# Second layer's scores from three float32r products instead of four float16 ones, and the first layer's maxima turned in bfloat16

## The edit

The two parts of queries and keys are float32r in both layers, in one set of buffers; the second layer's product of the two low parts is dropped, so that three products are left. The reduction of the first layer's maxima writes a small float32 tile `neg`. VectorE copies it as bfloat16 into columns 0 and 64 of `neg_max` and writes the rest, `neg` minus that copy, as bfloat16 into the columns beside them, 1 and 65. The turning multiplies this bfloat16 `neg_max` by a bfloat16 identity. The first layer's scores take the shift through `ones_r`, as before.

```diff
--- before.py
+++ after.py
@@ -7,7 +7,7 @@
 
 F32 = mybir.dt.float32
 F32R = mybir.dt.float32r
-F16 = mybir.dt.float16
+BF16 = mybir.dt.bfloat16
 ALU = mybir.AluOpType
 ACT = mybir.ActivationFunctionType
 AX = mybir.AxisListType
@@ -439,7 +439,9 @@
         den_t = sb("den_t", [P, G1, HT])
         recip_t = sb("recip_t", [P, G1, HT])
         tile_max = sb("tile_max", [P, HT, G0, 2])
-        neg_max = sb("neg_max", [P, HT, P])
+        neg = sb("neg", [P, HT, G0])
+        neg_max = sb("neg_max", [P, HT, P], BF16)
+        ident_b = sb("ident_b", [P, P], BF16)
         shift = [sb(f"shift{i}", [P, S], F32R) for i in range(2)]
         raw = [sb(f"raw_{n}", [P, TT, G1, D1]) for n in ("k", "q")]
         turned = [sb(f"turned{i}", [P, HT, G1, D1]) for i in range(2)]
@@ -448,15 +450,9 @@
         inv = [sb(f"inv{i}", [P, HT * G1]) for i in range(2)]
         high, low = {}, {}
         for i in range(2):
-            with ExitStack() as scope:
-                for n in ("k", "q"):
-                    high[0, n, i] = sb(f"{n}_high{i}", [P, S], F32R, scope)
-                    low[0, n, i] = sb(f"{n}_low{i}", [P, S], F32R, scope)
-            with ExitStack() as scope:
-                for n in ("k", "q"):
-                    high[1, n, i] = sb(f"{n}1_high{i}", [P, S], F16, scope)
-                    low[1, n, i] = sb(f"{n}1_low{i}", [P, S], F16, scope)
-            room = sb(f"operands{i}", [P, 4, S])
+            for n in ("k", "q"):
+                high[n, i] = sb(f"{n}_high{i}", [P, S], F32R)
+                low[n, i] = sb(f"{n}_low{i}", [P, S], F32R)
 
         scores = ctx.enter_context(nc.psum_tensor("scores", [P, 4, HALF], F32))
         o_acc = ctx.enter_context(nc.psum_tensor("o_acc", [P, HALF], F32))
@@ -486,6 +482,7 @@
         act_freed = sem("act_freed")
         dve_freed = sem("dve_freed")
         high_ok = sem("high_ok")
+        neg_step = sem("neg_step")
         neg_max_ok = sem("neg_max_ok")
         scores_ok = sem("scores_ok")
         exp_ok = sem("exp_ok")
@@ -665,7 +662,7 @@
                 par = e.t % 2
                 for h in range(G0):
                     r = slice(h * D0, (h + 1) * D0)
-                    mm = pe.matmul(maxima_banks(e)[:, h, :], high[0, "q", par][r, tile(half * HT + qt)], high[0, "k", par][r, tokens(n)],
+                    mm = pe.matmul(maxima_banks(e)[:, h, :], high["q", par][r, tile(half * HT + qt)], high["k", par][r, tokens(n)],
                                    start=True, stop=True)
                 mm.then_inc(work_full, 1)
 
@@ -681,7 +678,7 @@
                         wait_freed(pe, ITEM["qT", t, n])
                 if kt == KT // 2:
                     wait_freed(pe, ITEM["k" if l == 0 else "kT", t, 1])
-                kh, kl, qh, ql = high[l, "k", par], low[l, "k", par], high[l, "q", par], low[l, "q", par]
+                kh, kl, qh, ql = high["k", par], low["k", par], high["q", par], low["q", par]
                 if (t, n, kt) == (0, 0, 0):
                     wait_freed(pe, ITEM["R", 0, (1, 1, HT - 1)])
                 units = [UNIT_NO[t, n, kt, u] for u in range(UNITS_OF[t])]
@@ -692,7 +689,7 @@
                 if l == 0:
                     products = ((kh, qh), (kl, qh), (kh, ql), (None, shift[par]))
                 else:
-                    products = ((kh, qh), (kl, qh), (kh, ql), (kl, ql))
+                    products = ((kh, qh), (kl, qh), (kh, ql))
                 for i, (kk, qq) in enumerate(products):
                     for h in range(g):
                         r = slice(h * d, (h + 1) * d)
@@ -757,7 +754,7 @@
                     pe.wait_ge(neg_max_ok, 2 * turn0_no(e.t) + e.i + 1)
                     for j in range(HT):
                         for r in columns(e):
-                            mm = pe.matmul(w[r, tile(j)], neg_max[:, j, r], ident[:, :], start=True, stop=True)
+                            mm = pe.matmul(w[r, tile(j)], neg_max[:, j, r], ident_b[:, :], start=True, stop=True)
                 elif e.kind in ("kT", "qT"):
                     which = "kq".index(e.kind[0])
                     pe.wait_ge(scaled_ok, ITEM[e.kind[0] + "r", e.t, e.i].rope)
@@ -824,7 +821,7 @@
                 par = e.t % 2 if e.kind not in ("ct", "xt") else None
                 if e.kind in HIGHS:
                     act.wait_ge(work_full, e.full)
-                    act.activation(high[TURN[e.t][1], e.kind[0], par][:, tokens(e.i)], w, ACT.Copy).then_inc(high_ok, 1)
+                    act.activation(high[e.kind[0], par][:, tokens(e.i)], w, ACT.Copy).then_inc(high_ok, 1)
                 elif e.kind == "T":
                     act.wait_ge(work_full, e.full)
                     act.activation(shift[par][:, tokens(e.i)], w, ACT.Copy).then_inc(act_freed, 1)
@@ -863,7 +860,12 @@
                 dve.tensor_reduce(tile_max[:, qt, :, n:n + 1], maxima_banks(e), AX.X, ALU.max, negate=True).then_inc(dve_freed, 1)
                 if (n, qt) == (1, HT - 1):
                     dve.wait_ge(dve_freed, e.dve)
-                    dve.tensor_reduce(neg_max[:, :, 0:D0 + 1:D0], tile_max[:, :, :, :], AX.X, ALU.min).then_inc(neg_max_ok, 1)
+                    no = 2 * turn0_no(e.t) + half
+                    dve.tensor_reduce(neg[:, :, :], tile_max[:, :, :, :], AX.X, ALU.min).then_inc(neg_step, 1)
+                    dve.wait_ge(neg_step, 2 * no + 1)
+                    dve.tensor_copy(neg_max[:, :, 0:D0 + 1:D0], neg[:, :, :]).then_inc(neg_step, 1)
+                    dve.wait_ge(neg_step, 2 * no + 2)
+                    dve.tensor_tensor(neg_max[:, :, 1:D0 + 2:D0], neg[:, :, :], neg_max[:, :, 0:D0 + 1:D0], ALU.subtract).then_inc(neg_max_ok, 1)
 
             def added(t, n, kt):
                 if kt == 0 or kt > last_sum(t):
@@ -947,11 +949,11 @@
             def entry(e):
                 w = work[:, e.banks[0], :] if e.banks and e.banks[0] < BANKS else None
                 if e.kind in HIGHS:
-                    l, n, par = TURN[e.t][1], e.kind[0], e.t % 2
-                    hi = high[l, n, par][:, tokens(e.i)]
+                    n, par = e.kind[0], e.t % 2
+                    hi = high[n, par][:, tokens(e.i)]
                     dve.wait_ge(work_full, e.full)
                     dve.wait_ge(high_ok, e.high)
-                    dve.tensor_tensor(low[l, n, par][:, tokens(e.i)], w, hi.bitcast(F32) if l == 0 else hi, ALU.subtract).then_inc(dve_freed, 1)
+                    dve.tensor_tensor(low[n, par][:, tokens(e.i)], w, hi.bitcast(F32), ALU.subtract).then_inc(dve_freed, 1)
                 elif e.kind in ("kr", "qr"):
                     rotate(e, w)
                 elif e.kind == "out":
@@ -981,7 +983,9 @@
             dve.memset(ones[0][:, :], float(D0) ** 0.5)
             dve.memset(ones[1][:, :], 1.0)
             dve.memset(ones_r[:, :].bitcast(F32), 1.0)
-            dve.memset(neg_max[:, :, :], 0.0).then_inc(consts_ok, 1)
+            dve.memset(neg_max[:, :, :], 0.0)
+            dve.wait_ge(ident_in, 16)
+            dve.tensor_copy(ident_b[:, :], ident[:, :]).then_inc(consts_ok, 1)
             dve.wait_ge(tables_in, 16 * 2)
             run(rowmax, lambda t, n, kt: None, added, entry, on_vector)
```

## The computation

```python
def layer0(x, context):                       # x (4, 1024, 512), context (4, 1024, 384)
    h = layernorm(x) * gamma + beta
    Q, K, V = h @ Wq, context @ Wk, context @ Wv          # 16 heads of 64
    attn = softmax(einsum('bihd,bjhd->bhij', Q, K)) * 64 ** -0.5
    return x + einsum('bhij,bjhd->bihd', attn, V) @ Wo + bo

def layer1(x, context):
    xn = x * rsqrt(mean(x * x) + 1e-5) * norm_w
    q, (k, v) = xn @ wq, context @ wkv                    # 16 heads of 32
    q, k = rotate(q), rotate(k)
    q, k = q / norm(q), k / norm(k)
    attn = softmax(einsum('bqhd,bkhd->bhqk', q, k) * 32 ** 0.5)
    return x + einsum('bhqk,bkhd->bqhd', attn, v) @ wout

out = layer1(layer0(x, ctx_768), ctx_768)
```

## Where the time went without the edit

| quantity | value |
|---|---|
| measured time, median of 3 | 3254.33 us (3251.52 to 3255.21) |
| profiled execution | 3254.17 us, span 3252.4 us |
| TensorE busy (matmul) | 3110.8 us, 96% |
| TensorE weight loads busy | 1578.3 us, 49% |
| VectorE busy | 2275.3 us, 70% |
| ScalarE busy | 1394.3 us, 43% |
| GpSimd busy | 485.4 us, 15% |
| mean granted TensorE clock | 0.992 of full speed |

### One profiled run, no edit

The page is one execution under the profiler, slowest core; times in us unless marked ns, Lnnn a source line. Parts: engine busy times, 40 slices in busy tenths (PEclk is TensorE's granted clock), DMA queues, the critical chain, the costliest instruction groups (busy, mean ns, idle before and its releaser), DMA issues.

```text
span 3252.4 us, 73488 instructions
## 1 busy us (share of the span) xinstructions
PE 3110.8 (96%) x31964; PEld 1578.3 (49%) x31964; DVE 2275.3 (70%) x2548; ACT 1394.3 (43%) x1472; POOL 485.4 (15%) x221
## 2 busy tenths in 40 slices
PE   6999999999999999999999999999999999999997
PEld 3555555554355455545345555454434455555441
DVE  3677776686776776678767776767866777776766
ACT  2333333556433333356633333335563333334554
POOL 1000001352000000236000000024401000013530
PEclk8999999999999999999999999999999999999999
DMA  3001010111111010011111110102012010000001
GB/s 112 15 25 26 21 26 16 53 29 39 46 52 28 22 26 22 19 58 27 38 46 50 26 26 22 26 15 61 21 41 74 22 27 23 23 25 20 22 18 35
DMA packets 178406, 107.31 MB, mean 33 GB/s; under 512 B 81452, under 2 KB 147116, under 8 KB 178088
## 3 DMA queue, kind: packets, MB, share of 16 engines
q1 hardware_dynamic: 178088, 102.60, 12.0%
HBM read 93.12 MB, written 9.42 MB: 32 GB/s over the span
## 4 chain that ended last, share of the span: by engine, by line
PE 83%; DVE 8%; ACT 3%; issue 3%; DMA 2%; SPq 1%; POOL 0%; ACTq 0%; DVEq 0%; POOLq 0%
PE scores L700 19%; PE o_acc L712 19%; PE work L739 12%; PE work L733 12%; PE work L782 10%; PE work L668 5%; DVE acc L879 3%; PE work L771 3%; ACT probs L812 2%; PE work L760 1%; DVE tile_max L863 1%; PE work L765 1%; PE work L775 1%; DVE stats L899 1%; PE work L792 1%
## 5 line engine op out<-in xcount | busy, mean ns | idle before, releaser
L812 ACT ACTIVATE probs<-scores 128x1024 f32<-128x1024 f32 (+1 forms) x768 | 980.6, 1309 | 512.6 <-PE scores L700 506.7
L863 DVE TENSOR_REDUCE tile_max<-work 128x2 f32<-128x1024 f32 x496 | 606.7, 1223 | 481.3 <-PE work L668 478.6
L879 DVE TENSOR_TENSOR acc<-acc,probs 128x1024 f32<-128x1024 f32 (+1 forms) x544 | 859.1, 1579 | 32.9 <-ACT probs L812 10.2
L712 PE MATMUL o_acc<-probs,v_tok 128*64 128x512 f32 (+1 forms) x4096 | 772.4, 607 | 0.2 <-ACT probs L812 0.2
L994 POOL TENSOR_TENSOR inv<-sumsq,power 128x16 f32<-128x16 f32 x64 | 186.2, 2909 | 1998.2 <-DVE sumsq L942 1998.2
L782 PE MATMUL work<-wo,o_sum 128*32 128x512 f32 (+1 forms) x2072 | 399.6, 600 | 34.5 <-issue 19.5
L712 PEld LDWEIGHTS o_acc<-probs,v_tok 128*64 128x64 f32 (+1 forms) x4096 | 164.8, 122 | 346.4 <-issue 334.9
L964 DVE TENSOR_TENSOR resid<-work,resid 128x512 f32<-128x512 f32 x384 | 261.6, 685 | 90.7 <-PE work L782 90.6
L700 PE MATMUL scores<-q_high,k_high 32*128 32x512 f16 (+1 forms) x2048 | 308.6, 392 | 16.1 <-ACT probs L812 14.2
L700 PE MATMUL scores<-q_high,k_low 32*128 32x512 f16 (+1 forms) x2048 | 302.4, 383 | 0.0
L700 PE MATMUL scores<-q_low,k_high 32*128 32x512 f16 (+1 forms) x2048 | 301.7, 382 | 0.0
(11 more groups left out here) (78 smaller groups left out, 2654.4 us busy)
## 6 DMA issues: line engine op xcount, KB each, us to landing
recip<-rows_dram SPq DMA_DIRECT2D x380, 64.0 KB, 2.2
stage<-in_x_dram SPq DMA_DIRECT2D x8, 1024.0 KB, 6.8
wq<-in_L_xattn_Wq_dram SPq DMA_DIRECT2D x32, 256.0 KB, 2.8
resid<-in_x_dram SPq DMA_DIRECT2D x8, 1024.0 KB, 5.3
wo<-in_L_xattn_Wo_dram SPq DMA_DIRECT2D x32, 256.0 KB, 2.8
out_dram<-resid SPq DMA_DIRECT2D x8, 1024.0 KB, 4.2
wk<-in_L_xattn_Wk_dram SPq DMA_DIRECT2D x32, 192.0 KB, 2.5
wv<-in_L_xattn_Wv_dram SPq DMA_DIRECT2D x32, 192.0 KB, 2.5
```

The costliest lines, as they stand in the source:

```text
L712: mm = pe.matmul(o_acc[h * d:(h + 1) * d, :], v_tok[par][:, kt, h * d:(h + 1) * d], probs[:, unit_slot(t, n, kt, h // 2), h % 2, :], start ...
L812: act.activation(block_probs(t, n, kt), scores[:, 2 * (no % 2):2 * (no % 2) + g, :], ACT.Exp, scale=(1.0, float(D1) ** 0.5 / QK_SCALE ** 2 ...
L863: dve.tensor_reduce(tile_max[:, qt, :, n:n + 1], maxima_banks(e), AX.X, ALU.max, negate=True).then_inc(dve_freed, 1)
L879: dve.tensor_tensor(a, block_probs(t, n, 0) if kt == 1 else a, block_probs(t, n, kt), ALU.add).then_inc(add_ok, units)
```

## Forecast, written ahead of the run

The prediction took TensorE to set the pace, busy nearly all of the span and carrying 83% of the chain of waits. Sum: 3254 - 26 (scores) - 30 (turning) = about 3198 us, range 3165 to 3285 us.

## On the chip

Change in run time: -0.32%.

With the change the kernel takes 3243.52 us (median, 3239.83 to 3250.72) against 3255.21 us before (3251.21 to 3259.5) in runs side by side: ratio 0.9968, 95% interval 0.996 to 0.9977. By the ratio that is about 10 us less, where 56 us less were forecast. The profiled execution spans 3238.5 us.

What follows compares the result with a forecast made beforehand.

Steps and rivals of the forecast that it cites:

- 26 us from the second layer's scores: Second layer's scores: three float32r products for four float16 ones, 38 us less, some 12 us back for weight loads.
- 30 us from the turning: First layer's maxima: bfloat16 turning halves 67 us of TensorE time, 34 us less, minus 4 us charged for VectorE.
- float32r side by side: Second layer's scores: four float32r matmuls share the array as two do, 0.69 us per key tile instead of 0.84 us.
- The rival in which the loads of the four pass one after another: Second layer's scores: serial float32r loads make a key tile 1.14 us, 77 us more, about 3301 us; chance of slower 0.23.
- the weight load at the head of each block: Second layer, first product of a key tile: load not fully hidden, half of 0.09 us x 256, some 12 us back.
- the 38 us forecast: Second layer's scores: 0.15 us less per key tile x 256, before the weight load is charged.
- VectorE's two added operations: At the turning: 2 x 0.17 x 64 = 22 us of VectorE's own time; it has slack, so 4 us charged.

## Afterwards

### Why the prediction was wrong

The forecast was 3198 us (3165 to 3285): 26 us from the second layer's scores and 30 us from the turning of the maxima. The direction and the range held; the size did not, with 3243.52 us against 3255.21 us, 10 us less by the ratio 0.9968 (0.996 to 0.9977). With the three float32r products alone the kernel took 3241.81 us against 3251.66 us (0.9969), so all of the gain came from the scores and none from the turning.

**The main cause: the shorter turning lies in front of a wait.** The forecast halved the turning's 67 us of TensorE time and took nearly all of it as time, since TensorE is busy 96% of the span and carries 83% of the chain. The step that failed is "30 us from the turning": busy time was taken for the critical path. The turning's largest shape did fall from 63.0 us to 23.8 us, more than the half that was forecast. But with the turning alone changed the kernel took 3250.51 us against 3252.2 us (0.9995, 0.9985 to 1.0005), nothing that can be measured. The next maxima product needs the PSUM bank in which the denominators lie, and starts about 0.1 us behind the end of ScalarE's copy of them, which takes 0.60 us. That copy runs while TensorE does the turning: at 48 of the 64 turnings the median from the turning's first matmul to the maxima product is 0.97 us before and 0.97 us after, now with an idle stretch of 0.58 us in it. With the copy cut to 64 columns (0.23 us) the stretch fell to 0.60 us and the kernel with the change to 3222.74 us, while the kernel before fell only to 3249.01 us, both against 3252.2 us: the copy, hidden before, was what the saved time ran into. At 13 other turnings the next operation waits for nothing and the stretch did get shorter, by some 9 us in all; why the turning alone shows none of it in the time stays open.

**The scores: float32r side by side, right.** That four float32r matmuls on 32 rows share the array as two on 64 rows do was right: the second and third product start 0.23 us apart. The rival in which the loads of the four pass one after another at 95 ns each did not come; the first product's four loads lie within 0.19 us, 50 ns of the loader's busy time each. The Trainium skill, in "TensorE: Matmul & The Clock Gate", section "The mechanism", says that small matmuls on different rows of the array overlap; the trace agrees, with four of them in each step of 0.23 us.

**The scores: the weight load at the head of each block, undersized.** The forecast charged half of the difference between the loads (186 ns against 94 ns), 12 us in all. The first product holds 0.34 us in float32r and 0.23 us in float16, 0.11 us x 256 = 28 us: nothing of it is hidden. The trace of the kernel before had this price already. In its first layer the float32r load runs under the product ahead where that one has the shape of the scores (64 rows), and the first product then holds 0.23 us; behind operations on all 128 rows the load starts only with the first matmul, which then holds 0.34 us. In the second layer no block finds an operation of its own shape (32 rows) ahead of it, and even behind the maxima products of 64 rows, at 30 of the 256 blocks, the first one holds 0.34 us. The dropped product and the steps behind it gave more than the 38 us forecast, (0.216 - 0.034) x 256 = 47 us, so a block shrank from 0.97 us to 0.90 us, 18 us in all instead of 26 us. With the change and its first product alone read as bfloat16, whose load takes 92 ns, the block fell to 0.80 us and the kernel to 3225.84 us against 3251.66 us. With three products kept in float16 and the turning left in float32 the kernel fell to 3222.38 us against 3252.2 us. The Trainium skill, in the same page under "Weight-path perf modes", says that the fast weight load is on for 128 weights unless the type is float32. The loads of 128 columns agree: 94 ns in float16, 92 ns in bfloat16, 186 ns in float32r, which the profile names f32.

**The scores: not every saved microsecond is time.** The forecast took the blocks' saving one to one. The three float32r products alone gave 10 us (0.9969, 0.9959 to 0.9978) for 18 us, the three float16 products 30 us for 55 us. One place where it goes: an output projection in the second layer waits for VectorE's normalization of `o_sum`. TensorE's idle time ahead of this projection is 20.4 us before, 26.5 us with the change and 31.0 us with the three float16 products (the groups of the three kernels in this order):

```profile
L782 PE MATMUL work<-wo,o_sum 128*32 128x512 f32 x1088 | 141.8, 598 | 20.4 <-issue 14.7 <-DVE tile_max L863 4.6 <-DVE k_low L954 1.0
L779 PE MATMUL work<-wo,o_sum 128*32 128x512 f32 x1088 | 141.8, 598 | 26.5 <-issue 17.0 <-DVE tile_max L860 5.1 <-DVE k_low L956 4.3
L782 PE MATMUL work<-wo,o_sum 128*32 128x512 f32 x1088 | 142.6, 601 | 31.0 <-issue 15.4 <-DVE k_low L954 9.5 <-DVE tile_max L863 5.9
```

With the three float32r products alone it is 23.1 us, so this place holds only a part of what is missing. One of these waits, in the kernel after:

```profile
1540.08 0.92 DVE L890 TENSOR_TENSOR o_sum<-o_sum,recip 128x512 f32<-128x512 f32 x1
...
1541.10 0.64 PE L779 MATMUL work<-wo,o_sum 128*32 128x512 f32 x4 [0.47 <-issue]
```

And in the kernel before, in the same half:

```profile
1544.12 0.78 DVE L888 TENSOR_TENSOR o_sum<-o_sum,recip 128x512 f32<-128x512 f32 x1
...
1545.00 0.64 PE L782 MATMUL work<-wo,o_sum 128*32 128x512 f32 x4 [0.25 <-issue]
```

In both the projection starts 0.10 us behind VectorE's end, and TensorE's idle stretch grew from 0.25 us to 0.47 us; 0.14 us of that is VectorE's operation lasting 0.92 us instead of 0.78 us, for a reason that no run here shows. Where the rest of the given-back time goes was not followed place by place.

**VectorE's two added operations** take 187 and 197 ns, 64 times, 24.6 us of VectorE's time. The forecast charged 4 us for them. No run leaves them out alone, so their price is not shown. They are not what held TensorE at the 48 turnings, since with the short copy and both of them in place the stretch fell to 0.60 us; whether they ate part of the 9 us at the other turnings is open.

### What to carry to other kernels

An engine that is busy 96% of the span still has short work that hides another engine's turn. A chain of waits names what ended last, and not how closely the next wait stood behind it. Before the whole cost of such work is taken as gain, look at what the next operation waits for and how long ago that ended: here the copy ended 0.1 us before the next product started, so there was nothing to win. After such a change, search the profile for a new "issue" wait at the line behind the one made shorter.

When an operand type is exchanged to drop a product, price the weight load as well as the matmuls. Here it was hidden between products of one block but not at its head, and 0.11 us at the head of 256 blocks ate half of the 0.216 us that the dropped product gave. Look in the profile for a place where the new type already stands at the head of a block; the first layer had one.

### What was not expected of the hardware

A weight load of 128 columns takes 186 ns in float32r whether two of them (64 rows each) or four (32 rows each) are issued together, and four float32r products on 32 rows keep the 0.23 us step of two on 64 rows, against 0.22 us in float16; so it is above all the first load of a block that tells the types apart.

What hides a load is not only that something runs ahead of it. The float32r load of a 64-row product started 0.23 us early under another 64-row product; behind operations on all 128 rows it started with its own first matmul, and so did the load of a 32-row product behind a 64-row one. In all these cases the load was hidden only where the operation ahead had the same shape; no run here varies the shape alone.

Reading the same words as bfloat16, with every second 16-bit element left out, keeps the short load (92 ns, as 94 ns for packed float16).
